# Four buffers instead of two for the chunks of a 128-expert feed-forward

## The edit

The loaded chunks get four places (in probs) instead of two, and the results four places (in hatm) instead of two. A load of chunk c waits until chunk c - 4 is turned, and VectorE's copy of chunk c until the store of chunk c - 4 has landed. Each load counts on a semaphore of its own; these are the eight that the loads of the 16-expert feed-forward used before, waited for at a higher count. The loops over chunks on SyncE, ScalarE and VectorE are written out. GpSimd waits for four semaphores of stores instead of two.

```diff
+BUF3 = 4
...
-        s3buf, s3T, y3 = (flat_hatm[:, 1024 * i:1024 * i + 1024].rearrange("p (b j n) -> p b j n", b=2, j=GRP) for i in range(3))
+        s3buf = probs[:, 0:2048].rearrange("p (b j n) -> p b j n", b=BUF3, j=GRP)
+        s3T = flat_hatm[:, 0:1024].rearrange("p (b j n) -> p b j n", b=2, j=GRP)
+        y3 = flat_hatm[:, 1024:3072].rearrange("p (b j n) -> p b j n", b=BUF3, j=GRP)
...
-        c_wloaded = [sem(f"c_wloaded{i}") for i in range(RING2)]
+        ring_loaded = [sem(f"ring_loaded{i}") for i in range(RING2)]
-        e_sloaded = [sem(f"e_sloaded{i}") for i in range(2)]
-        e_stored = [sem(f"e_stored{i}") for i in range(2)]
+        e_stored = [sem(f"e_stored{i}") for i in range(BUF3)]
...
-            for b in range(2):
-                sp.dma_start(s3buf[:, b], chunk[b]).then_inc(e_sloaded[b], 16)
-            with sp.Fori(1, NC // 2) as i:
-                for b in range(2):
-                    sp.wait_ge(s["e_turned"], 2 * i + (b - 1))
-                    sp.dma_start(s3buf[:, b], chunk[2 * i + b]).then_inc(e_sloaded[b], 16)
+            for c in range(NC):
+                if c >= BUF3:
+                    sp.wait_ge(s["e_turned"], c - BUF3 + 1)
+                sp.dma_start(s3buf[:, c % BUF3], chunk[c]).then_inc(ring_loaded[c], 16)
...
-                def turn(c, b, i):
-                    pe.wait_ge(e_sloaded[b], 16 * i + 16)
+                def turn(c):
+                    pe.wait_ge(ring_loaded[c], 16 * E2 // RING2 + 16)
                     for j in range(GRP):
-                        mm = pe.transpose(PS[:, b, j * P:(j + 1) * P], s3buf[:, b, j], ident)
+                        mm = pe.transpose(PS[:, c % 2, j * P:(j + 1) * P], s3buf[:, c % BUF3, j], ident)
                     mm.then_inc(s["e_turned"], 1)
...
                 def store(c, p):
                     act.wait_ge(s["e_ocopied"], c + 3)
-                    act.dma_start(chunk[c], y3[:, p]).then_inc(e_stored[p], 16)
+                    act.dma_start(chunk[c], y3[:, c % BUF3]).then_inc(e_stored[c % BUF3], 16)
 
                 copy(0, 0)
-                with act.Fori(0, NC // 2 - 1) as i:
-                    copy(2 * i + 1, 1)
-                    store(2 * i, 0)
-                    copy(2 * i + 2, 0)
-                    store(2 * i + 1, 1)
+                for c in range(1, NC - 1):
+                    copy(c, c % 2)
+                    store(c - 1, (c - 1) % 2)
                 copy(NC - 1, 1)
                 store(NC - 2, 0)
                 store(NC - 1, 1)
...
-                for b in range(2):
-                    pool.wait_ge(e_stored[b], 16 * NC // 2)
+                for b in range(BUF3):
+                    pool.wait_ge(e_stored[b], 16 * NC // BUF3)
...
-                    dve.tensor_copy(y3[:, p].rearrange("p j n -> p (j n)"), bank(2 + p)).then_inc(s["e_ocopied"], 1)
-
-                copy(0, 0)
-                copy(1, 1)
-                with dve.Fori(1, NC // 2) as i:
-                    for p in range(2):
-                        dve.wait_ge(e_stored[p], 16 * i)
-                        copy(2 * i + p, p)
+                    if c >= BUF3:
+                        dve.wait_ge(e_stored[c % BUF3], 16 * (c // BUF3))
+                    dve.tensor_copy(y3[:, c % BUF3].rearrange("p j n -> p (j n)"), bank(2 + p)).then_inc(s["e_ocopied"], 1)
+
+                for c in range(NC):
+                    copy(c, c % 2)
```

More of the change, by code:

```diff
@@ L335, in _ @@
             for b in range(RING2):
-                sp.dma_start(w2buf[:, b], dram["w2"][b]).then_inc(c_wloaded[b], 16)
+                sp.dma_start(w2buf[:, b], dram["w2"][b]).then_inc(ring_loaded[b], 16)
             for b in range(RING2):
                 sp.wait_ge(s["c_down"], b + 1)
-                sp.dma_start(w2buf[:, b], dram["w2"][RING2 + b]).then_inc(c_wloaded[b], 16)
+                sp.dma_start(w2buf[:, b], dram["w2"][RING2 + b]).then_inc(ring_loaded[b], 16)
             for h in range(2):
@@ L941, in up @@
                 def up(e, b, i):
-                    pe.wait_ge(c_wloaded[b], 16 * i + 16)
+                    pe.wait_ge(ring_loaded[b], 16 * i + 16)
                     for f in range(FF2):
@@ L1033, in products @@
                     mm.then_inc(s["e_out"], 1)
-                turn(0, 0, 0)
+                turn(0)
                 pe.wait_ge(s["e_wloaded"], 16 * NC)
@@ L1039, in routed3 @@
                     if c + 1 < NC:
-                        turn(c + 1, (c + 1) % 2, (c + 1) // 2)
+                        turn(c + 1)
                     products(c, c % 2)
```

## The program it belongs to

```python
def _L3_ffn_ref(x, wg, we):
    E = 128
    D = 128
    C = 32
    ...
    loc1 = jnp.take_along_axis(jnp.cumsum(mask1, axis=0), e1[:, None], 1)[:, 0].astype(jnp.int32) - 1
    ...
    v1 = (loc1 < C).astype(xt.dtype)
    v2 = (loc2 < C).astype(xt.dtype)
    idx1 = e1.astype(jnp.int32) * C + jnp.minimum(loc1, C - 1)
    idx2 = e2.astype(jnp.int32) * C + jnp.minimum(loc2, C - 1)
    buf = jnp.zeros((E * C, d), dtype=xt.dtype)
    buf = buf.at[idx1].add(xt * v1[:, None])
    buf = buf.at[idx2].add(xt * v2[:, None])
    yb = jnp.einsum('ecd,edf->ecf', buf.reshape(E, C, d), we).reshape(E * C, d)
    y = (g1 * v1)[:, None] * yb[idx1] + (g2 * v2)[:, None] * yb[idx2]
    return y.reshape(B, S, d)
```

## Where the time went without the edit

| what | value |
|---|---|
| time, median of 3 runs | 1029.22 us (1028.97 to 1031.26) |
| time of the profiled execution | 1030.01 us |
| its span | 1028.2 us |
| granted TensorE clock, mean over the span | 0.831 |
| busy: PE, DVE, ACT, POOL | 720.5, 575.4, 326.2, 289.9 us |
| last scatter landed, first load issued | 973.26 us |
| last store landed | 999.00 us |

### Its profile

How to read it: one execution, slowest core, us unless ns; L and a number is a source line. 1 busy time by engine, 2 the same in 40 slices (tenths; PEclk the granted TensorE clock), 3 DMA queues, 4 the chain that set the end, 5 groups by cost and what they waited for, 6 DMA issues and landing times.

```text
span 1028.2 us, 20094 instructions
## 1 busy us (share of the span) xinstructions
PE 720.5 (70%) x7748; PEld 511.3 (50%) x7763; DVE 575.4 (56%) x1250; ACT 326.2 (32%) x602; POOL 289.9 (28%) x372
## 2 busy tenths in 40 slices
PE   2776499978959999766897666666392589983050
PEld 2553144445657768445565454455292366652040
DVE  6775777745547667478345575685112555556321
ACT  1111366532211322354232553553130155540010
POOL 2222011104544463301145354001303102220605
PEclk9987699989989999988798775685586799996585
DMA  9100000001100000000040000000152400005152
GB/s 365 70 1 1 8 7 7 3 2 39 37 2 2 2 1 0 2 1 1 10 180 13 1 1 1 1 1 1 47 176 57 181 2 2 1 1 204 59 147 59
DMA packets 28662, 43.53 MB, mean 42 GB/s; under 512 B 6720, under 2 KB 20288, under 8 KB 28080
## 3 DMA queue, kind: packets, MB, share of 16 engines
q1 hardware_dynamic: 21904, 36.06, 10.2%
q0 software_dynamic: 1808, 4.07, 1.3%
q10 hardware_dynamic: 4880, 2.43, 0.8%
HBM read 34.52 MB, written 7.60 MB: 41 GB/s over the span
## 4 chain that ended last, share of the span: by engine, by line
issue 54%; POOL 14%; PE 11%; POOLq 8%; DVE 7%; DMA 3%; ACT 1%; DVEq 1%; SPq 0%; ACTq 0%
POOLq L1412 4%; POOL ln_rstd L1413 3%; PE PS L793 3%; POOLq L1547 3%; POOL X L1546 2%; PE PS L944 2%; DMA hatm<-slots 2%; POOL hatm L1556 2%; PE PS L952 1%; POOL probs L1518 1%; POOL arena L1513 1%; DVE probs L1618 1%; POOL slots L1551 1%; POOL mx L1454 1%; POOL probs L1459 1%
## 5 line engine op out<-in xcount | busy, mean ns | idle before, releaser
L793 PE MATMUL PS<-HT,arena 128*128 128x128 f32 (+1 forms) x640 | 81.1, 287 | 6.4 <-DVE hatm L1618 4.7
L793 PEld LDWEIGHTS PS<-HT,arena 128*128 128x128 f32 x640 | 76.8, 200 | 10.7 <-DVE hatm L1618 6.0
L893 PE MATMUL PS<-HT,wx 128*128 128x512 f32 x160 | 81.0, 633 | 1.5 <-ACT HT L1082 1.5
L1411 POOL TENSOR_TENSOR ln_var<-ln_mv,eps_col 128x1 f32<-128x1 f32 (+1 forms) x66 | 16.5, 250 | 230.0 <-DVE ln_mv L1625 207.3
L1546 POOL TENSOR_TENSOR X<-X,arena 128x512 f32<-128x512 f32 x40 | 50.6, 1267 | 81.8 <-DVE arena L1618 81.6
L372 PE MATMUL PS<-pack_const,H 128*128 128x128 f32 x96 | 22.1, 387 | 63.2 <-DVE H L1630 49.7
L1618 DVE TENSOR_TENSOR arena<-arena,PS 128x512 f32<-128x512 f32 x40 | 27.5, 687 | 61.8 <-ACT arena L1304 61.8
L810 PE MATMUL PS<-hat,vsrc 128*64 128x512 f32 x256 | 59.4, 599 | 1.9 <-ACT arena L1269 1.7
L1513 POOL TENSOR_TENSOR arena<-hatm 128x512 f32<-128x512 f32 x32 | 40.1, 1272 | 65.4 <-DVE hatm L1618 65.4
L1518 POOL TENSOR_TENSOR probs<-probs,rden 128x512 f32<-128x512 f32 x32 | 32.7, 1043 | 89.6 <-DVE rden L2042 89.5
L901 PEld LDWEIGHTS PS<-wx,arena 128*128 128x128 f32 x320 | 42.8, 197 | 25.9 <-issue 15.5
(11 more groups left out here) (390 smaller groups left out, 1684.3 us busy)
## 6 DMA issues: line engine op xcount, KB each, us to landing
arena<-in_w SPq DMA_DIRECT2D x16, 512.0 KB, 4.9
arena<-in_w SPq DMA_DIRECT2D x8, 1024.0 KB, 11.1
wx<-in_moe SPq DMA_DIRECT2D x20, 192.0 KB, 2.4
arena<-in_attn SPq DMA_DIRECT2D x1, 3072.0 KB, 21.4
slots<-hat SPq DMA_DIRECT2D x1, 2048.0 KB, 14.8
arena<-in_attn SPq DMA_DIRECT2D x1, 2048.0 KB, 7.8
hatm<-slots SPq DMA_DIRECT2D x8, 256.0 KB, 3.1
outs<-hatm ACTq DMA_DIRECT2D x8, 256.0 KB, 2.8
```

The lines of the kernel that those rows point to most:

```text
L793: mm = pe.matmul(PS[:, (2 * (r % 2) + i) if rope else r, c * P:(c + 1) * P], weight[:, f * P:(f + 1) * P], src[:, t, :], start=True, stop= ...
L893: mm = pe.matmul(bank(2 * h + i), wx[:, p, i], HT[:, 512 * h:512 * h + 512], start=True, stop=True)
```

## Timing with the edit

Change in run time: -0.43%.

| what | before | after |
|---|---|---|
| time, median of 19 runs each | 1029.38 us (1027.74 to 1036.09) | 1025.33 us (1023.12 to 1031.43) |
| ratio after to before, 95% interval | | 0.9957 (0.994 to 0.9974) |
| time of the profiled execution | 1030.01 us | 1024.42 us |
| its span | 1028.2 us | 1022.6 us |
| first chunk load issued | 973.26 us | 971.71 us |

The kernel became faster by 0.43%, about 4 us. The spans of the two traces differ by 5.6 us: 4.10 in the stage that was changed, and 1.55 in code ahead of it that is the same in both.

A forecast was written before the change was run, and what follows sets the result against it. No engine was full: TensorE waited for loads, VectorE for stores. TensorE's undisturbed pace gave 4.2 us, a DMA charge of 1.9 left 2.3; 3.4 was taken, so 1025.8 us, range 1023.8 to 1027.9.

The forecast's parts named there:

- the waits: Last scatter to first gather: TensorE's later load waits (2.8 us) and VectorE's store waits (4.0) leave; first-chunk wait (23.2) stays.
- The rival that it named: Same stage: four loads and stores in flight slow each transfer, total rate and time stay near 1028.6 us; same 0.18.
- the pace of TensorE: Chunk turns and products: six follow at the undisturbed 1.60 us; the last product ends at 991.4 instead of 995.64 us.
- The tail after it: After the last product: VectorE's copy and the last store of 2.51 us stay as they are.
- the 4.2 us: Gain up to the end of the last product at TensorE's undisturbed pace, before any charge for DMA.
- the charge for the DMA engines: Chunk loads and stores: at 281 GB/s a chunk in and out needs at least 1.87 us, costing 1.9 over seven chunks.
- loops at no price: Chunk loops: unrolling them, and two more waits on GpSimd, were priced at nothing.
- the forecast of 3.4 us: Whole change: gain taken a little over the middle between 2.3 us with the DMA charge and 4.2 without.

## Review

### Why the prediction was right, and where two of its steps were wrong

**The main cause.** The stage runs at TensorE's own pace, 1.60 us a chunk, once both rings of buffers (one for loaded chunks, one for results) have four places. Before, a place of the load ring was busy for a load of 3.0 to 4.2 us and a turn of 0.7, a place of the result ring for a copy of 0.7 us and a store of 2.3 to 4.4 us. With two places that is 1.9 to 2.5 us a chunk on the load side and 1.5 to 2.6 on the store side, so neither ring could keep up with TensorE for long. The stage from the first load issued to the last store landed fell from 25.74 us (25.20 in a second trace) to 21.64; the whole kernel fell from 1029.38 to 1025.33 us, a ratio of 0.9957 (0.994 to 0.9974). It takes both rings: with four load places alone the stage took 23.80 us, with four result places alone 24.08 us, with neither, the loops written out, 24.82 us. One ring alone brings 1.0 or 0.7 us, both together 3.2 us, more than the sum, since each hid the other. The interval of the whole time with both rings widened overlaps with those of either ring alone; it is the stage in the traces, one for each version, that parts them, and one such length varied by 0.5 us in two traces of the same kernel. That it takes both rings for the whole gain stands clear of this, the 1.0 and 0.7 us of one ring alone not by much. Three places were not tried.

**Right: the waits.** The prediction said that TensorE's waits for later loads and VectorE's waits for stores would leave the path and that the wait for the first chunk would stay. After the change TensorE waits 23.1 us once, for the first chunk, and VectorE for no store. The rival that it named, transfers slowed so much that the total rate stays, missed: the mean rate of the stage rose from 163 to 195 GB/s.

**Right within 0.4 us: the pace of TensorE.** The prediction put the last product 4.2 us earlier, from an undisturbed pace of 1.60 us a chunk. Measured from the first load it came 3.82 us earlier (18.56 against 22.38 us). The pace was 1.60 us. The second chunk's products still took 1.38 instead of 1.08 us: the granted clock was 0.50 (1.2 GHz) while TensorE waited 23.1 us for the first chunk and through the unbroken work on the first products behind that, and it rose to 1.00 (2.4 GHz) during those products. The last chunk's products waited 0.25 us for ScalarE. The tail after it, which was taken as unchanged, fell from 3.36 to 3.08 us, mostly since the last store took 2.29 us instead of 2.51. Together that is the 4.10 us. That the 4.2 us came so near is in part luck: 0.38 us were missing before the last product, and 0.28 us were gained behind it, where nothing was forecast.

**Wrong: the charge for the DMA engines.** The prediction held that the DMA engines, at a full rate of 281 GB/s, need longer than 1.60 us for a chunk in and out, and so took 3.4 us of gain instead of 4.2. Measured, nothing of that charge came. The rate was fair (232 GB/s at a share of 0.86 after the change, which is 270 at a full one), but the use of it was not: loads and stores need not both flow within the time of the products. Four loads go out at once, and 200 GB/s moved in the 4.8 us ahead of the first product, where 109 had before; the 4.23 MB of the stage had 21.64 us, a mean of 195 GB/s. Single loads did take longer (median 3.5 us instead of 3.1), but with four places nobody waited for it. With the products of every second block left out, which cut TensorE's time for a chunk's products from 1.08 to 0.65 us, and every transfer kept, the stage fell to 19.28 us, so the DMA engines were not what held it at 21.64. This goes for eight chunks. A chunk in and out every 1.60 us would be 328 GB/s, more than those full rates (an estimate from the chunk's bytes), and in the 8.00 us at full pace only 232 and 222 GB/s were moved; the lead of the loads and the stores that landed late made up the rest. In a longer stage the charge could come due; no run here tries it.

**Wrong: loops at no price.** The prediction gave the written-out loops nothing. In the kernel before, on the chain of work that ended last, a wait inside a loop, whose count depends on the turn of the loop, released its load or store 0.15 to 0.16 us after the event, against 0.02 us written out. Three to four such links lay on the chain, some 0.4 to 0.6 us (an estimate). With two places a side and the loops written out the stage was 0.92 and 0.38 us shorter than in the two traces of the kernel before, which fits but doesn't prove the size, since two traces of one kernel lie 0.5 us apart and that version also has a semaphore for each load. Whether the loops would cost anything with four places was not tried.

This did no harm to the sum, which put TensorE's undisturbed pace in place of the measured times and so took away the loops' part with the waits, unnamed. What made the forecast of 3.4 us too small by 0.7 against the stage's 4.10 is the charge for the DMA engines. The measured time of 1025.33 us stood 0.5 under the predicted 1025.8; the whole times alone, whose interval is 2.7 to 6.2 us of gain, couldn't tell 3.4 from 4.2.

**How long a place is taken.** The Trainium skill, in "DMA: Bandwidth & Descriptors", section "Anatomy of one DMA — SWDGE (gpsimd) path", puts the time of a DMA issued by GpSimd at a fixed part of about 2 us and a part that grows with the bytes, and gives about 2.6 us for 256 KB (an estimate from its formula). The transfers here are of 256 KB and issued by SyncE and ScalarE, and the undisturbed ones are near it: the last stores, with little beside them, took 2.29 to 2.62 us and the first loads 2.8 to 3.0. No run here has another size of chunk, so the two parts are not told apart.

### What to carry to other kernels

Ask of each ring of buffers how long one place is taken, from issue to landing and through the instruction that frees it, and divide by the pace of the engine that should be the limit: here 3 to 5 us against 1.60 us, so two places are short on the load side and on the store side at once. When two rings are short together, each alone shows only part of the gain, so widen both before judging. In a short stage, charge the transfer rate for the whole stage with its head start, not chunk by chunk; in a long one the lead is used up, and the rate of a chunk in and out may count again (not tried here).

### What the runs showed of the hardware that had not been expected

Leaving out every second group of 32 output rows, half of all products, did not shorten TensorE's part: a chunk's 8 products took 1.07 us, as all 16 had taken 1.08, while 8 products with all four row groups kept took 0.64 to 0.65 us. The 128 x 32 products of the four row groups thus ran side by side. The Trainium skill, in "TensorEngine Tiling (Array Packing)", section "Available Configurations", lists 128 x 32 as a configuration of four tiles of the array. The trace agrees, and adds that leaving two of the four unused saves no time.

The first chunk load was issued between 970.15 and 977.77 us in the eight traces, though the code that runs ahead of it is the same in all; in two traces of the kernel before alone it was 973.26 and 977.77. So a change of 4 us can't be read from the whole time of one run of each kernel, while the stage, which varied by 0.5 us in two traces, shows it in one.
